# AdaLN block with a gated mixer and eight experts: earlier gate and x rows for block 0, a second weight stage, a 128-row bias product, plain last stores

**Trace summary.** The page is one execution under the profiler, slowest core; times in us unless marked ns, Lnnn a source line. Parts: engine busy times, 40 slices in busy tenths (PEclk is TensorE's granted clock), DMA queues, the critical chain, the costliest instruction groups (busy, mean ns, idle before and its releaser), DMA issues.

```text
span 839.2 us, 18375 instructions
## 1 busy us (share of the span) xinstructions
PE 714.7 (85%) x6366; PEld 546.4 (65%) x6366; DVE 526.8 (63%) x1271; ACT 350.8 (42%) x694; POOL 400.5 (48%) x486
## 2 busy tenths in 40 slices
PE   4996999999999995506999899999999999999700
PEld 3464565666656563405988799988899998899600
DVE  6872567768676777653657555557655556755374
ACT  4541456474546634123344333334433334433253
POOL 1252045465454647440554555555555556555512
PEclk9997999999999997856999999999999999999955
DMA  8125354434453427163536533324532333332398
GB/s 281 74 45 128 58 178 120 132 93 132 110 110 75 109 71 209 56 207 113 138 52 163 138 50 50 50 46 132 151 63 40 49 50 50 52 50 46 86 262 145
DMA packets 76907, 87.41 MB, mean 104 GB/s; under 512 B 16168, under 2 KB 67640, under 8 KB 76736
## 3 DMA queue, kind: packets, MB, share of 16 engines
q1 hardware_dynamic: 47712, 45.40, 19.2%
q0 software_dynamic: 19104, 26.75, 19.0%
q10 hardware_dynamic: 10048, 14.72, 5.3%
HBM read 53.45 MB, written 37.59 MB: 108 GB/s over the span
## 4 chain that ended last, share of the span: by engine, by line
PE 55%; DVE 14%; issue 8%; DMA 7%; POOL 6%; ACT 6%; SPq 1%; POOLq 0%; ACTq 0%; DVEq 0%
PE bank L285 17%; PE bank L286 17%; PE bank L287 17%; DMA ga_row<-modulation_rows 2%; DVE r_sb L984 2%; PE bank L1718 2%; DVE sq L911 1%; DMA moe_sum<-y_w,idcur 1%; POOL x L504 1%; DVE weight_pool L1183 1%; ACT xn L696 1%; DMA weight_pool<-in_W2T 1%; DVE rT L989 1%; POOL expert_lists L524 1%; PE bank L1461 1%
## 5 line engine op out<-in xcount | busy, mean ns | idle before, releaser
L846 ACT ACTIVATE r_sb<-bank,b1c 128x256 f32<-128x256 f32 x288 | 119.4, 473 | 236.4 <-PE bank L287 229.8
L612 POOL DMA_INDIRECT moe_sum<-y_w,idcur x72 | 117.9, 1637 | 169.8 <-DVE y_w L1358 148.7
L285 PE MATMUL bank<-xmT,weight_pool 128*128 128x256 f16 x400 | 110.2, 276 | 1.6 <-DVE xmT L1330 1.6
L286 PE MATMUL bank<-xmT,weight_pool 128*128 128x256 f16 x400 | 110.2, 276 | 0.0
L287 PE MATMUL bank<-xmT,weight_pool 128*128 128x256 f16 x400 | 110.2, 275 | 0.0
L285 PE MATMUL bank<-weight_pool,rT 128*128 128x256 f16 x400 | 109.0, 273 | 0.1
L287 PE MATMUL bank<-weight_pool,rT 128*128 128x256 f16 x400 | 109.0, 273 | 0.0
L286 PE MATMUL bank<-weight_pool,rT 128*128 128x256 f16 x400 | 109.0, 273 | 0.0
L1347 DVE TENSOR_TENSOR rT<-r_sb,rT 128x512 f16<-128x512 f32 x144 | 100.5, 698 | 5.0
L1345 DVE CAST rT<-r_sb 128x512 f16<-128x512 f32 x144 | 62.7, 435 | 61.0 <-ACT r_sb L846 58.1
L1358 DVE SCALAR_TENSOR_TENSOR y_w<-bank,wcur,b2w 128x256 f32<-128x256 f32 x72 | 31.5, 478 | 94.1 <-PE bank L287 88.8
(11 more groups left out here) (268 smaller groups left out, 1771.0 us busy)
## 6 DMA issues: line engine op xcount, KB each, us to landing
xm<-expert_lists SPq DMA_DIRECT2D x37, 256.0 KB
front_pool<-in_x SPq DMA_DIRECT2D x16, 512.0 KB, 3.8
weight_pool<-in_W1T ACTq DMA_DIRECT2D x7, 1024.0 KB, 5.3
weight_pool<-in_W2T ACTq DMA_DIRECT2D x7, 1024.0 KB, 9.5
out_x<-modulation_rows SPq DMA_DIRECT2D x8, 512.0 KB, 10.3
out_x<-x POOLq DMA_DIRECT2D x8, 512.0 KB, 5.9
moe_sum<-h2x SPq DMA_DIRECT2D x7, 512.0 KB, 4.5
expert_lists<-filler SPq DMA_DIRECT2D x8, 264.0 KB, 2.1
```

The costliest lines, as they stand in the source:

```text
L285: pe.matmul(ps, sh, mh, start=first, stop=False)
L286: pe.matmul(ps, sh, ml, start=False, stop=False)
L612: pool.indirect_dma_start(out=moe_acc, out_offset=bass.IndirectOffsetOnAxis(ap=idcur[:, j:j + 1], axis=0), in_=y_w[:, j, :], in_offset=Non ...
L846: act.activation(hf[:, c, :], bank[c // 2][:, (c % 2) * T:(c % 2 + 1) * T], ACT.Relu, bias=b1c[:, e * KF + c:e * KF + c + 1], scale=1 / WS)\
```

**Starting point.**

| What | Value |
|---|---|
| TensorE busy | 714.7 us, 85% of the span |
| VectorE, GpSimd, ScalarE busy | 526.8, 400.5, 350.8 us |
| Block 0's gate: TensorE's bias product (L1516) waits for the gate multiply (L1012) | 8.4 us, once |
| Clock granted to TensorE, 63 to 71, 71 to 79, 79 to 90, 90 to 110 us | 1.00, 0.70, 0.75, 0.91 |
| DMA traffic from 71 to 79 us | 185 GB/s |
| Start to start of two successive 256-column float16 products | 0.11 us |
| 110 to 320 us (mixer): TensorE busy, clock | 202.65 of 210 us, 0.98 |
| 340 to 384 us (last block routed, lists closed): TensorE busy, clock | 9.38 of 44 us, 0.62 |
| 480 to 792 us (experts): TensorE busy, clock | 310.22 of 312 us, 1.00 |
| 792 to 839 us (final norm and stores): TensorE busy, share of DMA | 0, 0.80 |
| Issue of the last store to the end of the span | 829.20 to 839.2 us |

**Task.**

```python
x = L0_attn_hidden_states                       # (8, 512, 256), one block of 512 rows per batch entry
sa, ca, ga, sb, cb, gb = silu(c) @ wmod         # six rows of 256 for each of the 8 entries
ga, gb = sign * max(|.|, 0.25)
h = layernorm(x) * (1 + ca) + sa
x = x + ga * mixer(h)
#   mixer: p = h @ in_proj.T; h, gate = halves of p; causal grouped convolution (8 groups, 4 taps) of h;
#          r = (conv + conv_b) * silu(gate)
#          out = (silu(layernorm(r) @ fc.T + fc_b) @ cproj.T + cproj_b + r) @ out_w.T
h = layernorm(x) * (1 + cb) + sb
logits = h @ Wr.T + br                          # 8 experts, the two best for each token, softmax of the two
tgt2 = sum over the two of weight * (relu(h @ W1[e].T + b1[e]) @ W2[e].T + b2[e])
x = x + gb * (layernorm(h + tgt2) * gamma + beta)
```

**Patch.** Four edits in one. (1) The sync engine loads block 0's x rows right behind block 2's (`xa`), and its Ga row right after the modulation rows are stored, both ahead of the beta rows. (2) `in_w`, `conv_w` and `fc_w` become one tensor, which serves as a second float32 stage: odd experts are loaded there, even ones in the old stage, each with its own semaphore, and a load is issued one expert earlier. (3) The bias product takes all 128 rows of `bias_rows`, of which 126 are zero. (4) The last two blocks of `out` are stored plainly: block 6's rows of `out` (x1 and beta) are loaded back during the experts and added by GpSimd; block 7's x1 stays in the core, gets beta from GpSimd, and is added by VectorE. Both are written in two halves.

```diff
@@ -60,7 +60,6 @@
     PAYLOAD = 4
     WE = KD * FF + KF * D
     WQ = 4
-    BIAS_K = 33
     PAIRS = KI // 2
 
     gathered = nc.dram_tensor("expert_lists", (NE * REGION, RW), F32, kind="Internal").ap()
@@ -95,17 +94,24 @@
         cpb_rep = part(KI * 64)
         gfc_sum = part(D)
         assert at <= 3 * WE
-        stage_w = pool_f[:, 0:WE]
         front_f = sb("front_pool", [P, WE])
         split_of = [pool_f[:, (1 + n) * WE:(2 + n) * WE].bitcast(F16).rearrange("p (h n) -> p h n", h=2)
                     for n in range(2)] + [front_f[:, :].bitcast(F16).rearrange("p (h n) -> p h n", h=2)]
 
-        in_w = sb("in_w", [P, 2, KD * 2 * INNER], F16)
-        conv_w = sb("conv_w", [P, 2, KI * TAPS * G], F16)
-        fc_w = sb("fc_w", [P, 2, KI * D], F16)
+        mixer_w = sb("mixer_w", [P, 2 * WE], F16)
+        w_at = 0
+
+        def weight(n):
+            nonlocal w_at
+            w_at += 2 * n
+            return mixer_w[:, w_at - 2 * n:w_at].rearrange("p (h n) -> p h n", h=2)
+
+        in_w, conv_w, fc_w = weight(KD * 2 * INNER), weight(KI * TAPS * G), weight(KI * D)
+        assert w_at == 2 * WE
+        stage_of = [pool_f[:, 0:WE], mixer_w[:, :].bitcast(F32)]
         out_w = sb("out_w", [P, 2, KI * D], F16)
         comp_w = sb("comp_w", [P, 2, KD * D], F16)
-        bias_rows = sb("bias_rows", [64, D], F16)
+        bias_rows = sb("bias_rows", [P, D], F16)
         bias_hi = sb("bias_hi", [64, D], F16)
         bias_lo = sb("bias_lo", [64, D], F16)
         router_w = sb("router_w", [P, KD, NE])
@@ -235,12 +241,13 @@
...
+        W_LOADED = [sem("w_loaded_even"), sem("w_loaded_odd")]
         FIN_LOADED = [sem(f"fin_loaded_{b}") for b in range(NB)]
@@ -303,10 +310,11 @@
 
         def load_w(eng, e):
             w1, w2 = W1T[e:e + 1], W2T[e:e + 1]
-            eng.dma_start(stage_w[:, 0:KD * FF].rearrange("p (k n) -> p k n", k=KD),
-                          w1.rearrange("a (k p) n -> p (a k) n", p=P)).then_inc(S["w_loaded"], 16)
-            eng.dma_start(stage_w[:, KD * FF:WE].rearrange("p (k n) -> p k n", k=KF),
-                          w2.rearrange("a (k p) n -> p (a k) n", p=P)).then_inc(S["w_loaded"], 16)
+            stage = stage_of[e % 2]
+            eng.dma_start(stage[:, 0:KD * FF].rearrange("p (k n) -> p k n", k=KD),
+                          w1.rearrange("a (k p) n -> p (a k) n", p=P)).then_inc(W_LOADED[e % 2], 16)
+            eng.dma_start(stage[:, KD * FF:WE].rearrange("p (k n) -> p k n", k=KF),
+                          w2.rearrange("a (k p) n -> p (a k) n", p=P)).then_inc(W_LOADED[e % 2], 16)
 
         def wait_alone(eng, semaphore, value):
 
@@ -352,9 +360,11 @@
                          b2.partition_broadcast(P)).then_inc(S["b2_loaded"], 16)
             sp.wait_ge(S["xn_done"], 2)
             sp.dma_start(xa[:, :, :], rows_of(x_rows, 2)).then_inc(S["xa_loaded"], 16)
+            sp.dma_start(xr[:, :, :], rows_of(x_rows, 0)).then_inc(S["xr_loaded"], 16)
             sp.wait_ge(S["modrow_done"], 1)
             sp.dma_start(modd, modrow[:, :, :]).then_inc(S["mod_stored"], 16)
             sp.wait_ge(S["mod_stored"], 16)
+            sp.dma_start(ga_row[:, :], mod_bc(0, 0, 1)).then_inc(S["ga_loaded"], 16)
             sp.dma_start(rt_row[:, :, :].rearrange("p r d -> p (r d)"), mod_bc(0, 1, 3)).then_inc(S["rt_loaded"], 16)
             sp.wait_ge(S["consts_ready"], 3)
             sp.dma_start(moe_acc[TOKENS:TOKENS + T, :].rearrange("(p j) d -> p j d", j=TS),
@@ -363,9 +373,8 @@
             def body(i, front, mid, route, pre, pre2):
                 if front:
                     sp.dma_start(block_rows(out_rows, i), beta_row(i)).then_inc(S["beta_stored"], 16)
-                if mid:
-                    if not (isinstance(i, int) and i == 1):
-                        sp.wait_ge(S["x1_done"], (i - 1) * SUB)
+                if mid and not (isinstance(i, int) and i == 1):
+                    sp.wait_ge(S["x1_done"], (i - 1) * SUB)
                     sp.dma_start(xr[:, :, :], rows_of(x_rows, i - 1)).then_inc(S["xr_loaded"], 16)
                     sp.dma_start(ga_row[:, :], mod_bc(i - 1, 0, 1)).then_inc(S["ga_loaded"], 16)
                 if pre2 and not (isinstance(i, int) and i == 0):
@@ -393,6 +402,8 @@
             sp.wait_ge(S["row_done"], NB * SUB)
             sp.dma_start(rows_of(moe_acc, NB - 1), h2x[:, :, 0:D]).then_inc(S["row_stored"], 16)
 
+            sp.dma_start(rt_row[:, 0, :], mod_bc(NB - 1, 3, 4)).then_inc(S["rt_loaded"], 16)
+
             sp.wait_ge(S["fill_rows_ready"], 1)
             for e in range(NE):
                 at = sp.value_load(tab_fill[0:1, e:e + 1], min_val=0, max_val=NE * REGION - T)
@@ -410,6 +421,9 @@
                   .then_inc(S["meta_loaded"], 16)
 
             def expert(e, first, n):
+                if e == 2:
+                    sp.wait_ge(S["x1_stored"], (NB - 1) * 16)
+                    sp.dma_start(xn2[:, :, :], fin_rows(out_rows, NB - 2)).then_inc(S["x6_loaded"], 16)
                 with sp.Fori(0, n) as t:
 
                     g = sp.snap(first + t)
@@ -436,8 +450,14 @@
 
             sp.wait_ge(S["acc_added"], total * (16 * TS) + 16 * TS)
             for b in range(NB):
-                sp.dma_start(fin_v[b], fin_rows(moe_acc, b)).then_inc(FIN_LOADED[b], 16)
-            sp.wait_ge(S["out_added"], 16 * NB)
+                sp.dma_start(fin_v[b], (rows_of if b == NB - 1 else fin_rows)(moe_acc, b)).then_inc(FIN_LOADED[b], 16)
+            for h in range(2):
+                half = slice(h * (SUB // 2), (h + 1) * (SUB // 2))
+                sp.wait_ge(S["fin_x6"], h + 1)
+                sp.dma_start(fin_rows(out_rows, NB - 2)[:, half, :], fin_v[NB - 2][:, half, :])\
+                    .then_inc(S["out_stored"], 16)
+            sp.wait_ge(S["out_added"], 16 * (NB - 2))
+            sp.wait_ge(S["out_stored"], 64)
             sp.wait_ge(S["acc_filled"], 16)
 
 
@@ -531,6 +551,12 @@
                 wait_alone(pool, S["beta_stored"], (b + 1) * 16)
                 pool.dma_start(rows_of(out_rows, b), x1[:, :, :], accum_op=ALU.add).then_inc(S["x1_stored"], 16)
 
+            def keep_x1_last():
+
+                wait_alone(pool, S["rt_loaded"], (NB + 1) * 16)
+                for j in range(SUB):
+                    pool.tensor_tensor(x1[:, j, :], x1[:, j, :], rt_row[:, 0, :], ALU.add).then_inc(S["x1b_done"], 1)
+
             def h2_rows(b, rows):
                 pool.wait_ge(S["rt_loaded"], (b + 1) * 16)
                 for j in range(SUB):
@@ -583,7 +609,7 @@
 
             def expert(e, first, n):
                 if e == 1:
-                    add_x1(NB - 1)
+                    keep_x1_last()
                 b2e = b2r[:, e:e + 1, :]
                 with pool.Fori(0, n) as t:
                     g = pool.snap(first + t)
@@ -617,14 +643,20 @@
 
 
             pool.wait_ge(S["fin_g_loaded"], 16)
-            wait_alone(pool, S["x1_stored"], 16 * NB)
+            wait_alone(pool, S["x1_stored"], 16 * (NB - 1))
             def add_out(b):
 
                 pool.dma_start(fin_rows(out_rows, b), fin_v[b], accum_op=ALU.add).then_inc(S["out_added"], 16)
 
-            for b in range(NB):
+            for b in range(NB - 2):
                 pool.wait_ge(S["fin_mul"], b + 1)
                 add_out(b)
+            pool.wait_ge(S["x6_loaded"], 16)
+            wait_alone(pool, S["fin_mul"], NB - 1)
+            for h in range(2):
+                half = slice(h * (SUB // 2), (h + 1) * (SUB // 2))
+                pool.tensor_tensor(fin_v[NB - 2][:, half, :], fin_v[NB - 2][:, half, :], xn2[:, half, :], ALU.add)\
+                    .then_inc(S["fin_x6"], 1)
 
 
         @block.scalar
@@ -737,15 +769,18 @@
 
             def w_split(e, quarters=range(WQ)):
 
-                act.wait_ge(S["w_loaded"], (e + 1) * 32)
+                act.wait_ge(W_LOADED[e % 2], (e // 2 + 1) * 32)
                 for q in quarters:
                     c = slice(q * (WE // WQ), (q + 1) * (WE // WQ))
-                    act.activation(split_of[e % 3][:, 0, c], stage_w[:, c], ACT.Copy, scale=WS)\
+                    act.activation(split_of[e % 3][:, 0, c], stage_of[e % 2][:, c], ACT.Copy, scale=WS)\
                         .then_inc(S["w_conv"], 1)
 
             def w_next(e):
 
-                act.wait_ge(S["w_ready"], e * WQ)
+                if e == 1:
+                    act.wait_ge(S["u_ps"], NB * KD)
+                else:
+                    act.wait_ge(S["w_ready"], (e - 1) * WQ)
                 load_w(act, e)
 
             def body(i, front, mid, route, pre, pre2):
@@ -809,13 +844,14 @@
             act.wait_ge(S["conv_loaded"], 16)
             split_hi(conv_w[:, 0, :], conv_f)
             run(act, body)
-            w_next(1)
             xn2_norm(NB - 2, 0)
             xn2_norm(NB - 2, 1)
             keep_rstd(NB - 1)
             silu_u(NB - 1, 0)
             silu_u(NB - 1, 1)
             s_hi(NB - 1)
+            w_next(1)
+            w_next(2)
             h2T_hi(NB - 2)
```

(26 more changed lines are left out.)

**Estimate beforehand.** Mixer before 320 us and experts bound by TensorE, block 0's gated output and last stores by DMA. Sum: 841.5 - 5.0 (block 0) - 5.0 (bias product) - 2.0 (last stores) = 829.5 us, range 823.5 to 835.5.

**Effect.** New time over old: 0.9881, so faster.

The changed kernel takes 832.6 us (median of 4 runs, 831.37 to 833.16) against 843.19 us for the kernel before in the same comparison: a ratio of 0.9881 (95% interval 0.9845 to 0.9918), so 10.0 us less (6.9 to 13.1). The profiled execution took 832.78 us.

A forecast was written before the change was run, and what follows sets the result against it.

The forecast's parts named there:

- 5.0 us at block 0: Block 0's gate wait: next gate projection starts near 78.4 instead of 82.9, 4.5 us off, plus 0.5 us of spared low clock.
- 5.0 us from the bias products: Mixer: the extra 0.2 us around each bias product goes; some 26 of 32 lie where TensorE sets the pace, 5 us off.
- 2.0 us from the last stores: Kernel's end: plain halves issued near 830.3 land about 3 us later, replacing an accumulating store issued at 829.20; 2 us off.
- nothing from the second stage: Expert stage: TensorE is busy 310 of 312 us from 480 on and expert 1 is loaded early, so no gain.
- The way to the other side: Early expert loads (4 MB) delay block 7's modulation rows, bias gap isn't from row count, block 0's wait only moves: 844 us.

**Why the prediction came out right in sum, and where its steps missed.**

The forecast was 829.5 us (823.5 to 835.5), made of 5.0 us at block 0, 5.0 us from the bias products, 2.0 us from the last stores and nothing from the second stage. Measured: 832.6 us, 10.0 us less than before (6.9 to 13.1). The sum held by luck: the two terms at block 0 and for the bias products were too large, the term for the last stores was too small, the step on the second stage failed, and these errors nearly cancelled. The first two terms were booked at 10.0 us and gave 3.7 us in runs of their own; the last two were booked at 2.0 us and gave 5.8.

**The main cause of the outcome.** No single part carries it. What is best shown is the gain of the two parts that act late in the kernel: the plain last stores (3.7 us alone, interval 1.1 to 6.3, and 3.7 us in the trace between the first final load and the end) and the second weight stage (with it taken out of the whole change, the gain falls from 10.0 to 5.9 us; alone it gave 2.1 us, 4.6 less to 0.3 more). The early rows of block 0 and the 128-row bias product gave 1.6 and 2.1 us alone, with intervals that include zero. The four runs of one part each add up to 9.5 us.

**The step that failed: the second stage brings nothing.** It rested on TensorE being busy for 310 of 312 us from 480 us on, and on expert 1's weights being early. The place that mattered was before that stretch. Expert 1 has one tile of rows, so a load issued in it (446.3 us) is wanted one tile later, and ScalarE's split waited 4.1 us, until 456.3 us. That wait was in the table of waits of the kernel before (TensorE for VectorE's rT, up to 3.4 us, and the split for the load of W2). A second stage issues the load one expert earlier: the split begins at 452.06 us with no wait, and the whole change without it took 836.99 us instead of 832.6. From the 5th tile of rows to the 6th, the five kernels with one stage took 15.7 to 17.4 us, the three with two stages 13.6 or 13.7.

**Block 0: the mechanism was right, what was kept was not.** The prediction said that the wait for the Ga row turns into one for block 3's x rows, queued behind the same beta stores, that they land near 76 us, and that the next gate projection starts at 78.4 instead of 82.9. It started at 78.79, after rows that VectorE could take at 76.50. In the kernel before it had started at 82.66, behind the last bias product; the 82.9 is the fourth gate multiply of VectorE, and the projection needs only the third (81.37). So the projection moved by 3.9 us instead of 4.5, and the bias product of block 1 came 5.1 us earlier, 0.5 of them there before block 0's wait.

Alone, this part brought block 1 3.6 us forward, and 0.3 us was left at block 7, as one stage of the mixer took 40.78 us at a clock of 0.92 instead of 37.50 at 1.00; the kernel took 1.6 us less (3.9 less to 0.6 more). With the beta stores of blocks 0 and 1 moved behind block 3's rows, the remaining wait of 7.6 us vanished, TensorE kept its full clock (1.00 instead of 0.75 from 71 to 79 us, and instead of 0.87 from 79 to 90 us), and the kernel took 820.0 us. That run shows that those stores were what block 3's rows waited for. For the Ga row it isn't shown apart: every run that brought it forward took it out from behind the beta stores and from behind the x rows of block 0 at once. By the section "Queues, rings and completion order" of the page "DMA: Bandwidth & Descriptors" of the Trainium skill, descriptors (the pieces of a transfer) on one ring are consumed in ring order; the trace agrees, as block 3's rows, requested at about 65 us in both kernels, were usable at 76.50 us behind the beta stores and at 68.96 us ahead of them.

**Bias product: the mechanism was right, the term too large.** The product starts 0.11 us after the one before it, and is followed after 0.11, where it had 0.20 and 0.21. That is 0.2 us on each of 32. In the kernel before, the weight load of the 33-row product started with the product itself (both at 65.50 us), in the changed one 0.10 us ahead of it (64.70 and 64.80 us). The section "Step-by-step: what each phase is for" of the page "TensorE: Matmul & The Clock Gate" of the Trainium skill says that a weight load is pulled ahead of running products where the row groups don't conflict or where it goes to the background weight buffer; the 128-row load, 0.10 us ahead of its product while another on the same rows runs, agrees with the second. Why the 33-row load and the one right after it start late stays open. The prediction booked 5.0 us, and alone the kernel took 2.1 us less (4.6 less to 0.3 more). What came between: TensorE's waits from 110 to 325 us rose from 7.6 to 10.5 us, mostly for VectorE. The six stages between the first bias products of blocks 1 and 7, two of them at full clock in both kernels, took 222.86 us instead of 224.14, so 4.8 us of shorter products gave 1.3 us. TensorE sets the pace of the mixer less than its busy share of 96% suggests. The clock comes on top as scatter: a kernel whose mixer was unchanged arrived at block 7 3.2 us later than the kernel before.

**Last stores: right direction, too small, and for another reason.** The prediction took 2.0 us from an earlier landing. VectorE's and GpSimd's adds ran side by side and slowly (1.08 and 1.73 us each where 0.7 was booked for VectorE's), and VectorE's multiply beside them took 1.77 instead of 1.22 us, so that relative to the first final load the last store landed only about 0.7 us earlier. The rest is the closing of the program: after the last store had landed, the sync engine waited another 3.4 us in the kernel before and 0.6 us in the changed one. The prediction also counted no price for this edit elsewhere, and it has one. GpSimd's adds of beta to block 7's x1 (3.63 us, in expert 1) held up a cast of VectorE for 3.08 us instead of 0.43, and the 5th tile of expert rows came 2.5 us later behind the 4th (15.60 to 15.65 us instead of 13.13 to 13.15) in every kernel with the plain stores.

**The way to the other side did not come about.** It was that both early loads of expert weights delay the last block, with an unchanged bias gap, and 844 us. The loads were issued from 327.7 us on. With them and without them the whole change stored block 7's rows at 352.79 and 352.73 us and began the first expert's products at 384.31 and 383.84 us, so in these two traces they cost 0.5 us.

**What to carry to other kernels.**

When a wait for a DMA is removed, look for the next transfer that stands behind the same slow stores in the same queue: moving what is urgent ahead moved the wait; moving the slow stores behind everything urgent ended it, and the kernel went from 832.6 to 820.0 us, as much again as the four edits together had given. A weight buffer that is early for the average expert is late for one with a single tile; read the short cases, not the steady stretch. A stretch with an engine at 96% busy gave back 1.3 us of the 4.8 us that its instructions save, and a change worth 2 us in 840 needs the run of that part alone, since the clock moves one trace by 3 us. And an add that is moved to an idle engine isn't free: look at what the engine beside it was doing.

**What the runs showed of the hardware.**

- A kernel whose last stores are issued by GpSimd closed 3.4 us after the last landing, in all four such kernels; with the last stores issued by the sync and the scalar engine it was 0.4 or 0.6 us, in all four of those. The last stores were accumulating ones in the first four and plain ones in the others; which of the two differences counts isn't shown.
- Storing one 1 KB row to 512 rows of `out` took 10.3 us to land for 512 KB, against 3.8 us for the load of 512 KB of x rows (medians of the kernel before).
- A 33-row product among 128-row products cost 0.2 us beside its own 0.11: its weight load and that of the product behind it started late, with the products themselves.
- TensorE's clock between 110 and 325 us was 0.98, 0.98, 0.96 and 0.95 in four kernels with 33-row bias products in that stretch. The six stages from block 1 to block 7 took 224.1, 224.1, 227.5 and 227.5 us with it. The same stage took 35.5 us with a clock of 1.00 and 37.2 with 0.95.
- A cast by VectorE of 128x512 elements took 3.06 to 3.08 us instead of 0.43 when it began together with four float32 adds of 128x256 by GpSimd (3.6 us), in all four kernels that have these adds. VectorE's float32 multiply of 128x1024 beside GpSimd's last adds took 1.77 us instead of 1.22.
